# Attention scores of two pairs at once on 64-row tiles, with one exponential for both

**Profiler page.** One profiled execution on the slowest core, in us unless ns is written; L12 is line 12 of the kernel. 1 busy time (PEld: TensorE's weight loads), 2 busy tenths in 40 slices (PEclk: granted clock), 3 DMA queues, 4 the chain that ended last, 5 costly groups with the idle time before them and its releaser, 6 DMA issues.

```text
span 223.6 us, 4857 instructions; the slowest of 8 cores (221.1 to 223.6 us)
## 1 busy us (share of the span) xinstructions
PE 207.2 (93%) x1799; PEld 140.2 (63%) x1799; DVE 137.2 (61%) x296; ACT 124.7 (56%) x247; POOL 107.0 (48%) x161
## 2 busy tenths in 40 slices
PE   6598989899999999998899999999999999988995
PEld 6467656464464544546876766576677776664984
DVE  2667888996988766301845736474846557335561
ACT  2127797585776766877186555654535355435071
POOL 8457069999960003900441062827355462821261
PEclk9969999999999999999999999999999999999999
DMA  6899502010012000000000000624334252600001
GB/s 120 228 287 293 206 3 50 0 34 13 3 33 49 3 4 0 1 3 3 0 0 3 0 0 8 41 17 34 25 26 32 18 42 13 42 3 3 1 3 47
DMA packets 9512, 9.45 MB, mean 42 GB/s; under 512 B 1296, under 2 KB 7440, under 8 KB 9360
## 3 DMA queue, kind: packets, MB, share of 16 engines
q1 hardware_dynamic: 9488, 9.13, 22.9%
HBM read 6.31 MB, written 0.26 MB: 29 GB/s over the span
## 4 chain that ended last, share of the span: by engine, by line
PE 45%; POOL 17%; issue 16%; ACT 4%; DVE 3%; POOLq 0%; ACTq 0%
PE bank L772 7%; PE bank L734 7%; POOL a_probs L610 6%; PE bank L781 6%; POOL a_probs L602 6%; POOL a_probs L594 4%; PE bank L860 2%; PE bank L973 2%; PE bank L1009 1%; PE bank L883 1%; PE bank L984 1%; PE bank L1001 1%; PE bank L722 1%; PE bank L689 1%; PE bank L680 1%
## 5 line engine op out<-in xcount | busy, mean ns | idle before, releaser
L1420 DVE TENSOR_REDUCE a_neg_max<-bank 128x1 f32<-128x512 f32 x64 | 41.3, 684 | 8.6 <-PE bank L734 8.2
L1203 ACT ACTIVATE a_probs<-bank 128x512 f32<-128x512 f32 x64 | 35.5, 600 | 15.1 <-PE bank L772 14.0
L1268 ACT ACTIVATE a_probs<-bank 128x1024 f32<-128x1024 f32 (+1 forms) x24 | 22.0, 951 | 20.6 <-PE bank L973 19.9
L594 POOL TENSOR_SCALAR_AFFINE_SELECT a_probs<-a_probs 128x256 f32<-128x256 f32 (+1 forms) x24 | 11.3, 486 | 45.5 <-ACT a_probs L1268 45.5
L565 POOL TENSOR_TENSOR f_rstd<-f_var,minus_half 128x2 f32<-128x2 f32 x8 | 5.5, 706 | 42.3 <-DVE f_var L1464 42.3
L1538 DVE TENSOR_REDUCE a_neg_max<-bank 128x2 f32<-128x768 f32 (+1 forms) x16 | 17.5, 1092 | 8.3 <-PE bank L941 7.7
L984 PE MATMUL bank<-a_probs,x_all 128*64 128x512 f32 (+3 forms) x128 | 20.8, 445 | 0.0
L781 PE MATMUL bank<-a_probs,a_v_stack 128*32 128x512 f32 x128 | 17.9, 604 | 0.7 <-ACT a_probs L1203 0.7
L740 PE MATMUL bank<-a_select 128*128 128x256 f32 x109 | 17.6, 289 | 0.0
L740 PEld LDWEIGHTS bank<-a_select 128*128 128x128 f32 x109 | 15.8, 190 | 2.5 <-issue 1.7
L1253 ACT ACTIVATE b_q<-bank,later_consts 128x512 fp32r<-128x512 f32 x10 | 6.9, 688 | 14.5 <-PE bank L907 14.3
(11 more groups left out here) (203 smaller groups left out, 514.5 us busy)
## 6 DMA issues: line engine op xcount, KB each, us to landing
x_all<-in_x_all SPq DMA_DIRECT2D x3, 512.0 KB, 10.3
a_probs<-b_recip_den SPq DMA_DIRECT2D x48, 32.0 KB, 3.4
b_raw<-in_wqk_b SPq DMA_DIRECT2D x1, 1024.0 KB, 12.7
wide_consts<-in_wide SPq DMA_DIRECT2D x1, 704.0 KB, 12.4
x_all<-in_x_all SPq DMA_DIRECT2D x2, 256.0 KB, 4.4
fc_q<-in_fc_q SPq DMA_DIRECT2D x2, 256.0 KB, 12.1
b_raw<-in_wv_b SPq DMA_DIRECT2D x1, 512.0 KB, 11.0
b_wo<-in_wo SPq DMA_DIRECT2D x1, 512.0 KB, 11.7
```

The source lines that it names most:

```text
L594: last = nc.gpsimd.affine_select(out=to, in_=to, compare_op=ALU.is_ge, fill=0.0, base=0, pattern=[[0, 4 // len(blocks)], [1, P]], channel_ ...
L1203: nc.scalar.activation(PR[kt][:, p, :], score_bank(n)[:], ACT.Exp, scale=SCALE_A).then_inc(exp_done, 1)
L1268: nc.scalar.activation(to, src, ACT.Exp, scale=SCALE_B).then_inc(b_exp, 1)
L1420: nc.vector.tensor_reduce(NMW[g % 2][:, qt, 32 * p:32 * p + 1], pM[n % 3][:], AX.X, ALU.max, negate=True)\
```

**Starting point.**

| what | value |
|---|---|
| time, median of 3 | 224.02 us |
| profiled execution: time, span of its slowest core | 225.33 us, 223.6 us |
| PE (TensorE matmul) busy | 207.2 us, 93% |
| VectorE (DVE) busy | 137.2 us, 61% |
| ScalarE (ACT) busy | 124.7 us, 56% |
| GpSimd (POOL) busy | 107.0 us, 48% |
| granted TensorE clock, mean of that core | 0.991 |

**Task.**

```python
x = x + attn_a(layernorm(x))      # x: (8, 512, 128), 16 heads of 8, rotary; softmax over the batch's 512 tokens
x = x + ffn(layernorm(x))         # 128 -> 512 -> 128, silu, dequantized weights
x = x + attn_b(layernorm(x))      # 16 heads of 64, causal
x = x + ffn(layernorm(x))

# attn_a
q, k = rope(q), rope(k)
attn = softmax(einsum('abhqd,abhkd->abhqk', q, k) * hd ** -0.5)
out = einsum('abhqk,bhkd->abhqd', attn, v)
out = swapaxes(out, 1, 2).reshape(B, N, D) @ proj_w.T + proj_b
```

**Modification.** Two key operands per group replace four. Each is KS times a 0/1 column: copy 0 keeps pairs 0 and 2, copy 1 keeps pairs 1 and 3. ScalarE makes them, where GpSimd's zeroing and DMA copies (ScalarE for group 0) made them before. A score unit is now two matmuls on rows 0 to 63 and 64 to 127, into two neighbouring banks, and one exponential of 128x1024. Up to unit 22 of 32 the score units have a single slot of two banks; then two slots alternate. The maxima stay one matmul each, on 64 rows. In the lead of the loop, two matmuls on the opposite 64 rows (256 columns each) replace the two full ones that do no work for the result. The steps of the side work are shifted. In the last pair of the second attention, spreading, normalizing and the output product are done in two halves.

```diff
-        KP = [[Q2[p // 2][:, p % 2, :] for p in range(GP)],
-              [K2[p // 2][:, p % 2, :] for p in range(GP)],
-              [WL[:, 2 * p:2 * p + 2].rearrange("p j q n -> p (j q n)") for p in range(GP)]]
-        KP.append(KP[0])
+        KP = [slot[8 + 2 * n:10 + 2 * n] for n in (2, 3, 1, 0)]
...
-        pM, pS, pO, pX = [bank[0], bank[1], bank[6]], bank[2:4], bank[4], bank[5]
+        pM, pS, pO, pX = [bank[0], bank[1], bank[6]], (BANKS[:, 2:4, :], BANKS[:, 0:2, :]), bank[4], bank[5]
...
+        FIRST_ALTERNATE = (UNITS - AHEAD) // 4 * 2 + 1
+        PAD = 4
...
+        def score_slot(n):
+
+            return pS[0] if n < FIRST_ALTERNATE else pS[n % 2]
...
             def max_unit(n):
...
-                nc.tensor.matmul(pM[n % 3][:], QS[g][:, tokens], KP[g][p], start=True, stop=True).then_inc(max_filled, 1)
+                pe.wait_ge(padded, HALF * g + a + 1)
+                tokens, rows = slice(qt * P, (qt + 1) * P), slice(h * 2 * 32, (h + 1) * 2 * 32)
+                nc.tensor.matmul(pM[n % 3][:], QS[g][rows, tokens], KP[g][a][rows], start=True, stop=True).then_inc(max_filled, 1)
...
             def score_unit(n):
...
-                nc.tensor.matmul(score_bank(n)[:], KP[g][p][:, kt * P:(kt + 1) * P], QS[g], start=True, stop=True)\
-                    .then_inc(s_filled, 1)
+                if n < FIRST_ALTERNATE:
+                    wait(pe, exp_done, n)
...
+                for h in R:
+                    rows = slice(h * 2 * 32, (h + 1) * 2 * 32)
+                    last = nc.tensor.matmul(score_slot(n)[:, h, :], KP[g][a][rows, kt * P:(kt + 1) * P], QS[g][rows],
+                                            start=True, stop=True)
+                last.then_inc(s_filled, 1)
...
+            def pad(g, a):
+
+                act.wait_ge(stacked, 2 * g + 2)
+                nc.scalar.activation(KP[g][a], KS[g].bitcast(F32), ACT.Identity, scale=first("half")[:, a:a + 1], bias=0.0)\
+                    .then_inc(padded, 1)
...
-                nc.scalar.activation(PR[kt][:, p, :], score_bank(n)[:], ACT.Exp, scale=SCALE_A).then_inc(exp_done, 1)
+                nc.scalar.activation(PR[kt][:, a:a + HALF + 1:HALF, :], score_slot(n), ACT.Exp, scale=SCALE_A).then_inc(exp_done, 1)
...
-                if k < -4:
-                    keep_busy(2, pX)
-                if 0 <= k < UNITS:
-                    score_unit(k)
+                if k < FILL_UNTIL:
+                    fill_beside(k + AHEAD)
+                if 0 <= k < UNITS and k % 2 == 0:
+                    score_unit(k // 2)
...
-            spread(NP - 1)
             out_product(NP - 2)
-            out_product(NP - 1)
+            for c in range(FU):
+                spread(NP - 1, c, range(c, TT, FU))
+            for c in range(FU):
+                out_product(NP - 1, c, range(c, TT, FU))
```

More of the change, by code:

```diff
@@ L31 @@
 TOK = P // DA
+HALF = GP // 2
 UNITS = NG * GP * TT
+EXPS = UNITS // 2
 AHEAD = 20
@@ L46 @@
 R = range(2)
-FIRST = {"wqk": 64, "wv": 32, "bqk": 1, "bv": 1, "mask_q": 1, "mask_k": 1, "ones_k": 1, "sel_out": 36,
+FIRST = {"wqk": 64, "wv": 32, "bqk": 1, "bv": 1, "mask_q": 1, "mask_k": 1, "ones_k": 1, "half": HALF, "sel_out": 36,
          "ident": P, "sel_q": P, "sel_k": P, "rot": N}
@@ L291, in program @@
         stacked = sem("a_stacked")
-        pairs_set = sem("a_pairs_set")
-        pairs_in = sem("a_pairs_in")
-        pair_copied = sem("a_pair_copied")
+        padded = sem("a_padded")
         max_filled = sem("a_max_filled")
+        filled = sem("a_filled")
         max_reduced = sem("a_max_reduced")
@@ L341, in program @@
         block = ctx.enter_context(nc.Block())
-        STEPS = {'turn_x0': {2: -10, 3: 8}, 'turn_x1': {2: -7, 3: 11}, 'project': {1: -18, 2: -5, 3: 13}, 'rotate': {1: -18, 2: -5, 3: 12}, 'project_v': {0: -18, 1: -13, 2: -2, 3: 14}, 'turn_v': {0: -15, 1: -9, 2: -2, 3: 15}, 'values': {0: -15, 1: -9, 2: -2, 3: 14}, 'select_q': {1: -14, 2: 0, 3: 17}, 'select_k': {1: -12, 2: 4, 3: 20}}
-        LAST_STATISTICS = -AHEAD + 2
+        STEPS = {
+            "turn_x0": {2: -8, 3: 9},
+            "turn_x1": {2: -7, 3: 10},
+            "project": {1: -18, 2: -5, 3: 13},
+            "rotate": {1: -18, 2: -5, 3: 12},
+            "project_v": {0: -16, 1: -11, 2: -3, 3: 14},
+            "turn_v": {0: -14, 1: -5, 2: -1, 3: 16},
+            "values": {0: -14, 1: -4, 2: -2, 3: 14},
+            "select_q": {1: -14, 2: 1, 3: 17},
+            "select_k": {1: -10, 2: 5, 3: 21},
+        }
+        TURN = -3
+        FILL_UNTIL = -3
+        FILLERS = 2
+        LAST_STATISTICS = -AHEAD + 0
         LATE_BATCHES = 3
         LAST_STEP = UNITS + 9
+        FIRST_ALTERNATE = (UNITS - AHEAD) // 4 * 2 + 1
+        PAD = 4
         POOL_FROM = 3
@@ L352, in program @@
         FILL = {UNITS + 8: 1}
-        FFN_STEP = 41
+        FFN_STEP = 42
         def unit_at(k, stage):
@@ L370, in after_group @@
             return at_step(k, (20 if k >= UNITS else 22) + steps)
-        def score_bank(n):
-            return pS[n % 2] if n < UNITS - GP * TT else (*pS, *pM[0:2])[n % 4]
+        def score_slot(n):
+            return pS[0] if n < FIRST_ALTERNATE else pS[n % 2]
         def max_banks(i, part):
@@ L382, in projected_b, with spread_bank, out_bank @@
             return (bS if i == 0 else bM)[:, qk, :]
-        def spread_bank(i):
-            return bM[:, 0, :] if i == NP - 2 else bT
+        def spread_bank(i, c=0):
+            return bM[:, 0, :] if i == NP - 2 else (bT, bS[:, 0, :])[c]
+        def out_bank(i, c=0):
+            return bS[:, 1, :] if (i, c) == (NP - 1, 1) else bO
         @block.sync
@@ L394, in load_batches @@
                 sp.dma_start(dst, src).then_inc(xa_in[b], 16)
[L396 to L404, removed]
             def spread_recip(i):
@@ L418, in _ @@
             load_batches(0, 1)
+            load_batches(1, 1)
             sp.dma_start(C1[:, 0:split], d["first"][:, 0:split]).then_inc(first_in, 16)
-            load_batches(1, 1)
             sp.dma_start(C1[:, split:], d["first"][:, split:]).then_inc(tables_in, 16)
@@ L432, in _ @@
             sp.dma_start(WQK[:], d["wqk_b"]).then_inc(b_w_in, 16)
-            for g in range(1, NG):
-                copy_pairs(g)
             sp.wait_ge(masks_set, 6)
@@ L475, in norm @@
                     last.then_inc(xn_by_pool, 1)
[L477 to L480, removed]
             def split(w, hi, lo, done):
@@ L524, in query_weights_lo @@
                 pool.wait_ge(w_step, split.steps)
-                pool.wait_ge(s_filled, 3 * GP * TT)
                 nc.gpsimd.tensor_tensor(WL[:, j:j + 2], WQK[:, j:j + 2], WH[:, j:j + 2].bitcast(F32), ALU.subtract)\
@@ L616, in _ @@
                 nc.gpsimd.memset(NMW[r][:], 0.0).then_inc(nm_set, 1)
-            pairs_zero(0)
             for g in range(NG):
@@ L626, in _ @@
             pool.wait_ge(xn_ready, BPG)
-            pairs_zero(1)
             for b in range(BPG, 2 * BPG):
@@ L636, in _ @@
                 root(b)
-            pairs_zero(2)
             norm(3)
@@ L726, in max_unit @@
             def max_unit(n):
-                g, p, qt = n // (GP * TT), n // TT % GP, n % TT
+                g, j, qt = n // (GP * TT), n // TT % GP, n % TT
+                a, h = divmod(j, 2)
                 wait(pe, max_reduced, n - 2)
[L729 to L733, removed]
-                nc.tensor.matmul(pM[n % 3][:], QS[g][:, tokens], KP[g][p], start=True, stop=True).then_inc(max_filled, 1)
+                pe.wait_ge(padded, HALF * g + a + 1)
+                tokens, rows = slice(qt * P, (qt + 1) * P), slice(h * 2 * 32, (h + 1) * 2 * 32)
+                nc.tensor.matmul(pM[n % 3][:], QS[g][rows, tokens], KP[g][a][rows], start=True, stop=True).then_inc(max_filled, 1)
             def keep_busy(n, to):
@@ L740, in keep_busy, with fill_beside @@
                     nc.tensor.matmul(to[:, 0:2 * P], SEL[:, 0:P], SEL[:], start=True, stop=True)
+            def fill_beside(n):
+                h = 1 - n // TT % 2
+                rows = slice(h * 2 * 32, (h + 1) * 2 * 32)
+                if n > 0 and n % TT == 0:
+                    pe.wait_ge(filled, n)
+                for _ in range(FILLERS):
+                    last = nc.tensor.matmul(pX[:, 0:2 * P], SEL[rows, 0:P], SEL[rows], start=True, stop=True)
+                last.then_inc(filled, 1)
             def warm_up(n):
@@ L757, in score_unit @@
             def score_unit(n):
-                g, kt, p = n // (GP * TT), n // GP % TT, n % GP
+                g, kt, a = n // (HALF * TT), n // HALF % TT, n % HALF
                 pe.wait_ge(max_added, g + 1)
-                if n < 2:
+                if n == 0:
                     pe.wait_ge(stacked, 4)
-                if n < UNITS - GP * TT + 2:
-                    wait(pe, exp_done, n - 1)
-                elif n < UNITS - GP * TT + 4:
+                if n < FIRST_ALTERNATE:
+                    wait(pe, exp_done, n)
+                elif n == FIRST_ALTERNATE:
```

(85 more changed lines are left out.)

**Estimate beforehand.** The prediction took TensorE to bound the first attention's loop, with VectorE limiting the gain in its first part. It summed 224.0 - 7.4 + 2.5 - 0.4 = 218.7 us, with a range from 216.0 to 222.0 us.

**Effect.** Run time stayed within half a per cent, down by 0.42%.

The changed kernel takes 223.41 us in the median of 20 runs, the kernel before 224.33 us. The ratio is 0.9958 with a 95% interval of 0.994 to 0.9976, so it is faster by 0.4%.

A forecast was written before the change was run, and what follows sets the result against it.

The forecast's parts named there:

- strongest way to slower: First attention's loop: single slot makes TensorE wait, its clock falls; 7.4 us lost plus 3 us waits, 227 us; slower 0.10.
- 32 score matmuls' worth of work saved, 7.4 us: First attention's loop: 64 score matmuls cost as much as 32, so 32 x 0.23 = 7.4 us less TensorE work, on the path.
- 2.5 us given back to VectorE's slack and the single score slot: First attention's loop: little VectorE slack from 35 us, and score and exponential taking turns, cost 2.5 us of the saving.
- keep their cost: First attention's loop: the maxima were claimed to keep their number and cost; no time was put in the sum.
- 0.4 us for the start and the end: The start and the halves at the end were to bring about 0.4 us, the prediction's own allowance.
- The exponentials were read as 38.4 us: First attention, ScalarE: 64 x 0.60 = 38.4 us of exponentials against 32 x about 1.0 = 32 us, slightly less.

**Why the prediction was wrong.**

The prediction was 218.7 us and a range from 216.0 to 222.0; the measured 223.41 us is outside. The direction was right, the size was not.

**The main cause: TensorE's clock, and the slowest of eight cores.** Core spans at full clock went from 222.0 to 217.6 us, 4.4 us less. But 104 of 144 core spans of the changed kernel lost part of their clock, against 3 of 56 before. The slowest core ends at 221.65 us, 4.05 us behind a full-clock core, where before it was 0.7 us behind. So about 3.4 of the 4.4 us are taken back, and 0.9 us is what was measured. Had all cores kept full clock, the slowest 0.7 us behind the others as before, the kernel would have taken about 220 us, an estimate from these spans and the 1.75 us by which the time exceeds the slowest span. That is inside the range. The prediction had the clock only inside its strongest way to slower; its sum took full clock for granted. This is the step that failed.

**The first fall, between 32 and 40 us, comes from an idle stretch.** The change moved a turn and its copy two steps later, behind ScalarE's statistics, and TensorE waits 1.83 us for it. Right behind the wait six of eight cores ran at 1.2 GHz for 3.4 to 6.8 us, and each 3.4 us of it made the stretch from the first maximum to the last about 1.3 us longer (61.4, 62.6 to 62.8, 64.0 us). With 14 matmuls put into that wait no core in the profile fell there, and the kernel took 221.53 us, 0.9881 of the kernel before instead of 0.9958. The prediction spoke of the shifted steps not at all; it read the stages of the loop, not the lead before it.

**A second fall, between 42 and 50 us, has a cause that stays open in part.** With the gap filled, 12 of 32 core spans still lost clock. The height of the score matmuls matters there: with both of a unit on the same 64 rows, one after the other, it was 22 of 24, with both on all 128 rows 3 of 32, with TensorE busy for the same share just ahead of the fall. Matmuls added in this stretch as well gave 4 of 56, but cost full-clock cores 1.9 us, and the kernel took 222.95 us. That these matmuls saved the clock is not shown, as a run on the same chip without them, with half of each maximum left out, had 4 of 32.

**32 score matmuls' worth of work saved, 7.4 us: right in kind, and on the path only in part.** Two 64-row tiles do run side by side, in 0.23 us. With that alone taken away (both tiles on the same rows), full-clock cores took 3.9 us longer. Of the 32 score units 22 are issued ahead of the last maximum, 5.1 us at 0.23 us each, and from the first maximum to the last the kernel gained only 0.5 us. The ten behind it, 2.3 us, gave 2.2 us.

**2.5 us given back to VectorE's slack and the single score slot: too small, and the reason was another.** At full clock the net gain was 4.4 us by the medians (3.7 us on core 0) where 7.4 - 2.5 + 0.4 = 5.3 us was forecast. From the first maximum to the last exponential core 0 gained 2.7 us, where 4.9 us was forecast, so that the whole came near is in part luck. VectorE's maxima are not the limit: with each taken over half the keys a full-clock core gained only 1.1 us. TensorE itself now waits, for 3.7 us between 42 and 80 us where it waited 0.2 us: 1.6 us for VectorE's division of finished outputs, 0.9 us for exponentials in the single slot, 0.8 us for maxima, and 0.4 us for a copy. So a step of other work, which had its time while TensorE was full, weighs more than the slot that the prediction priced. A second slot was not tried. One part that runs showed and the sum lacked is the price of changing between 64-row and 128-row matmuls, about 0.2 us each time in the runs that alternate them; what it costs in the changed kernel was not measured. The maxima did not keep their cost either: some of them run beside another 64-row matmul, which the sum didn't count.

**0.4 us for the start and the end: too small on core 0.** There the first maximum starts 0.8 us earlier, but this start varies by 1.9 us between the cores of one execution. The end in halves gives 0.3 us (21.0 us behind the last exponential of the second attention, 21.3 before).

**The exponentials were read as 38.4 us, 64 times their mean.** ScalarE was busy with them for 35.5 us, as neighbours overlap, and for 32.5 us after the change. The sum didn't use the figure.

**What to carry to other kernels.**

The time of a kernel on eight cores is that of its slowest core, so a change that makes TensorE lighter has to be judged by how many cores keep their clock, not by the best one. Before TensorE work is removed, look for the stretches where it stands idle or has little left, ahead of the loop as well, and see which queue the awaited copy sits in. When TensorE loses work, other engines' steps that it used to cover become waits, so look at what each of its later instructions needs. Half-height tiles save time in pairs only; put singly between full-height matmuls they cost more than the full-height matmul that they replace.

**What was unexpected of the hardware.**

- An idle stretch of 1.83 us was followed by 1.2 GHz for 3.4 us, on one core 6.8 us (32.0 to 38.8 us), on six of eight cores; the other two had the same wait and kept 2.4 GHz. Each lower step of a core's mean clock is 1 to 2 us of its span (217.6, 219.6, 220.6, 222.0 us at 1.00, 0.99, 0.98, 0.975).
- More matmul work did not protect the clock when it was on 64 rows: with both score tiles on the same 64 rows 22 of 24 core spans were below 0.997, with both on 128 rows 3 of 32.
- A 64-row matmul of 512 columns between full-height ones takes 0.43 us from start to start, a full-height one among its like 0.23 us.
- Two maxima on opposite 64 rows, issued one behind the other and not meant as a pair, started within 10 ns of each other.
